# Two graph networks in one kernel: how the relation layers begin

## The diff under test

Five edits, all about how the relation layers begin.

- `x_pad`, `x1` and `rows_0` are laid out by partition, (128, 25 x 128), so that each partition's 25 rows are one run of 12.8 KB; a new table `table_0` holds `pair_0` in the same way for the load into `t.pairs`. `pair_0` is still stored by rows, for the gathers: the last convolution now makes four stores a group.
- SP's loads in layer 0 change order: `src`, `key`, `gbase`, slot keys, spares, rows, table, root and bias, 4 pulls, windows of 2 pairs, W, the other windows, `x1`. Root and bias have a semaphore of their own and are loaded for the next layer right behind the loop of turns.
- `root(l)` stands right behind the turning of the rows on TensorE, ahead of the wait for the new table and of pair 0's slots; on ScalarE `rooted(l)` stands ahead of the first take and the absolute values behind it.
- Bounds are spread over the four steps of pairs 0 to 3, where `apply` stands later. VectorE's `scaling` goes behind the means of these pairs.
- The 15 registers are loaded early: in layer 0 ahead of the turning, for later layers behind the loop of turns of the layer before. ScalarE begins `relations` with an activation that waits for nothing.

```diff
     @block.sync    # relations
-        e.dma_start(t.skey, d["slot_keys"][:, :]).then_inc(s_tb, 16)
         e.dma_start(t.idx, d["src_pt"][:, 0:EDGE_TILES]).then_inc(s_ix, 16)
         e.dma_start(t.key, d["key_pt"][:, 0:EDGE_TILES]).then_inc(s_ky, 16)
-        e.dma_start(t.rows, d["rows_0"].rearrange("(b p) f -> p b f", p=P)).then_inc(s_r0, 16)
-        e.dma_start(t.pairs, d["pair_0"].rearrange("(b p) h f -> p b (h f)", p=P)).then_inc(s_p0, 16)
         e.dma_start(t.gbase, d["gbase"].partition_broadcast(P)).then_inc(s_ky, 16)
+        e.dma_start(t.skey, d["slot_keys"][:, :]).then_inc(s_tb, 16)
         e.dma_start(t.spare[0:1, SPARE_PAD:], ...
+        e.dma_start(t.rows, d["rows_0"].rearrange("p (b f) -> p b f", f=RF)).then_inc(s_r0, 16)
+        e.dma_start(t.pairs, d["table_0"].rearrange("p (b f) -> p b f", f=2 * RF)).then_inc(s_p0, 16)
...
-        weights(0)
+        root_weights(0)
+        for j in range(G_AHEAD):
+            pull(j, slice(j, j + 1))
         e.wait_ge(s_ky, 32)
         windows_of(slice(0, TURN), TURN)
-        for j in range(TP):
+        for j in range(2):
             inverses(j)
-        for j in range(G_AHEAD):
-            pull(j, slice(j, j + 1))
+        weights(0)
+        for j in range(2, TP):
+            inverses(j)
         e.wait_ge(s_tr, 7)
...
+            if not last:       # behind the loop of turns
+                e.wait_ge(s_ab, 3 * l + 3)
+                e.wait_ge(s_rv, 7 * l + 7)
+                root_weights(l + 1)
     @block.tensor
+        n = (HALF + 1) * PIECES
+        e.wait_ge(s_sb, 16)
+        e.load(regs[0:n], t.spare[0:1, SPARE_PAD:SPARE_PAD + n])
         e.wait_ge(s_r0, 16)
...
+        def bounds(l, part):
+            if part == 0:
+                e.wait_ge(s_rv, 7 * l + 7)
                 e.wait_ge(s_on, 1)
                 e.wait_ge(s_ab, 3 * l + 3)
+            for r in range(part * (REL + 1) // PARTS, (part + 1) * (REL + 1) // PARTS):
+                e.matmul(p.psum[:, 3, 0:RF], t.ones, t.absw[:, r * RF:(r + 1) * RF], ...)
...
                     if h and fills:
                         apply(turn, h - 1, BATCH, j % HALF)
+                    elif fills and not last:
+                        bounds(l, j)
...
+            root(l)
             if l:
                 e.wait_ge(s_lo, 7 * l)
             else:
                 e.wait_ge(s_p0, 16)
-                e.wait_ge(s_sb, 16)
-            n = (HALF + 1) * PIECES
-            e.load(regs[0:n], t.spare[0:1, SPARE_PAD:SPARE_PAD + n])
             for c in range(6):
                 quad(0, 0, c)
             spares(0, 0)
-            if l:
-                root(l)
             pairs_of(0, 0, -1, HALF, True)
...
+            if not last:       # behind the loop of turns
+                e.load(regs[0:n], t.spare[0:1, SPARE_PAD:SPARE_PAD + n])
     @block.scalar
+        e.activation(t.first, p.small[:, 0:1], ACT.Copy)
         e.wait_ge(s_tb, 16)
...
+            rooted(l)
             take(0, 0)
-            if l:
-                rooted(l)
+            if not last:
+                absolute(l)
     @block.vector
+            e.wait_ge(s_rv, 7 * l + 7)
+            means(l, 0, 0, HALF, HALF)
             if not last:
                 scaling(l)
-            e.wait_ge(s_rv, 7 * l + 7)
-            means(l, 0, 0, HALF, HALF)
```

More of the change, by code:

```diff
@@ L584, in _ @@
     def _(e):
-        e.dma_start(d["x_pad"].rearrange("(b p) f -> p b f", p=P), t.x).then_inc(s_x, 16)
+        e.dma_start(d["x_pad"], t.x.rearrange("p b f -> p (b f)")).then_inc(s_x, 16)
         e.wait_ge(s_key, 1)
@@ L1135, in gcn_layer @@
     PARTS = (0, 2), (2, GB)
+    SETS = 4
     stays = fast and not last
@@ L2091, in relations @@
         "sources", "keys", "iota", "rows", "pairs", "x1", "ones", "slot_keys", "spare"))
-    s_w = p.sem("weights")
+    s_w, s_wb = p.sem("weights"), p.sem("root_weights")
     s_wi = [p.sem(f"inverses{k}") for k in range(TP)]
@@ L2239, in root @@
                     e.wait_ge(s_rv, 7 * l + c - 1)
+                elif c == 1 and l:
+                    e.wait_ge(s_hi, 7 * l - 4)
+                    e.wait_ge(s_lo, 7 * l - 4)
                 e.matmul(p.psum[:, 2 + c % 2, 0:(b1 - b0) * P], t.root, t.ht[:, b0 * P:b1 * P],
                          start=True, stop=True).then_inc(s_rt, 1)
-            e.wait_ge(s_rv, 7 * l + 7)
-            if l < 2:
+        def bounds(l, part):
+            if part == 0:
+                e.wait_ge(s_rv, 7 * l + 7)
                 e.wait_ge(s_on, 1)
                 e.wait_ge(s_ab, 3 * l + 3)
-                for r in range(REL + 1):
-                    e.matmul(p.psum[:, 3, 0:RF], t.ones, t.absw[:, r * RF:(r + 1) * RF], start=(r == 0), stop=(r == REL))
+            for r in range(part * (REL + 1) // PARTS, (part + 1) * (REL + 1) // PARTS):
+                e.matmul(p.psum[:, 3, 0:RF], t.ones, t.absw[:, r * RF:(r + 1) * RF], start=(r == 0), stop=(r == REL))
+            if part == PARTS - 1:
                 e.matmul(p.psum[:, 3, RF:RF + 1], t.ones, t.absw[:, (REL + 1) * RF:], start=True,
                          stop=True).then_inc(s_bd, 1)
-        root(0)
         for l in range(3):
@@ L2399, in rooted, with absolute @@
                              bias=t.bias).then_inc(s_rv, 1)
-            if l < 2:
-                if l:
-                    e.wait_ge(s_bd, l)
-                e.activation(t.absw[:, 0:REL * RF], t.wr.rearrange("p r o -> p (r o)"), ACT.Abs).then_inc(s_ab, 1)
-                e.activation(t.absw[:, REL * RF:(REL + 1) * RF], t.root, ACT.Abs).then_inc(s_ab, 1)
-                e.activation(t.absw[:, (REL + 1) * RF:], t.bias, ACT.Abs).then_inc(s_ab, 1)
-        rooted(0)
+        def absolute(l):
+            if l:
+                e.wait_ge(s_bd, l)
+            e.wait_ge(s_w, 16 * (l + 1))
+            e.activation(t.absw[:, 0:REL * RF], t.wr.rearrange("p r o -> p (r o)"), ACT.Abs).then_inc(s_ab, 1)
+            e.activation(t.absw[:, REL * RF:(REL + 1) * RF], t.root, ACT.Abs).then_inc(s_ab, 1)
+            e.activation(t.absw[:, (REL + 1) * RF:], t.bias, ACT.Abs).then_inc(s_ab, 1)
         for l in range(3):
@@ L2604, in scratch @@
     make("inverse", (NPAD, REL), F32)
-    make("x_pad", (NPAD, RF), F32)
-    make("x1", (NPAD, RF), F32)
+    make("x_pad", (P, BLOCKS * RF), F32)
+    make("x1", (P, BLOCKS * RF), F32)
     for l in range(4):
```

49 lines of the change are left out of this document (27 added, 22 removed).

## The computation

```
seg = tgt * 16 + type
agg = segment_sum(h[src], seg) / max(count, 1)        # (node, relation, 128)
out = einsum('nrd,rdo->no', agg, W) + h @ root + bias  # three layers, relu after the first two
```

## The kernel as it stood

| | |
|---|---|
| profiled execution | 3430.7 us |
| its span, first to last instruction | 3428.9 us |
| mean granted TensorE clock | 0.957 |
| busy: TensorE, VectorE, ScalarE, GpSimd | 2657.8, 2191.1, 1322.9, 1220.1 us |
| DMA | 313.35 MB, mean 91 GB/s |
| convolutions end, `relations` begins | about 1303 us |
| first gathers of layers 0, 1, 2 | 1323.8, 2034.6, 2735.2 us |

### Its profile

One profiled execution on the slowest core, in us unless ns is written; L12 is line 12 of the kernel. 1 busy time (PEld: TensorE's weight loads), 2 busy tenths in 40 slices (PEclk: granted clock), 3 DMA queues, 4 the chain that ended last, 5 costly groups with the idle time before them and its releaser, 6 DMA issues.

```text
span 3428.9 us, 80954 instructions
## 1 busy us (share of the span) xinstructions
PE 2657.8 (78%) x24551; PEld 1772.1 (52%) x24552; DVE 2191.1 (64%) x7930; ACT 1322.9 (39%) x2936; POOL 1220.1 (36%) x1269
## 2 busy tenths in 40 slices
PE   3337777768899994888888878888888788888887
PEld 1323333335556683555555555556555555555555
DVE  6689999976454463655566656566666556656565
ACT  0149999963222212333333333333333333333332
POOL 3020000000000002555555535555555455555554
PEclk9569999999999997999999999999999999999999
DMA  0011111121110026444444444444444444444443
GB/s 25 20 57 46 44 44 46 43 65 47 32 45 23 10 78 182 115 120 122 122 121 120 120 112 123 122 122 117 122 121 127 124 113 120 122 121 121 121 122 82
DMA packets 240377, 313.35 MB, mean 91 GB/s; under 512 B 41585, under 2 KB 213724, under 8 KB 240268
## 3 DMA queue, kind: packets, MB, share of 16 engines
q1 hardware_dynamic: 199596, 225.59, 24.9%
q0 software_dynamic: 40672, 86.39, 8.6%
HBM read 268.23 MB, written 43.59 MB: 91 GB/s over the span
## 4 chain that ended last, share of the span: by engine, by line
PE 24%; DMA 15%; issue 10%; DVE 4%; another core or an unknown queue 3%; POOL 3%; ACT 1%; DVEq 0%; SPq 0%; POOLq 0%; ACTq 0%
DMA arena<-pair,arena 15%; PE psum L2289 7%; PE psum L2302 7%; PE psum L2313 4%; PE psum L2266 3%; POOL arena L2206 3%; DVE arena L2478 2%; DVE arena L2474 1%; PE psum L2279 1%; DVE arena L2484 1%; PE psum L2240 0%; DVE arena L2514 0%; PE psum L2247 0%; DMA arena<-in_gbase 0%
## 5 line engine op out<-in xcount | busy, mean ns | idle before, releaser
L2206 POOL DMA_INDIRECT arena<-pair,arena x1212 | 1161.8, 959 | 936.8 <-DMA h<-h 360.4
L2484 DVE SCALAR_TENSOR_TENSOR arena<-psum,arena,work 128x304 f32<-128x304 f32 x606 | 427.7, 707 | 701.3 <-DMA h<-h 437.5
L2302 PE MATMUL psum<-arena 128*128 128x304 f16 x3939 | 571.1, 294 | 27.1 <-issue 23.9
L2420 ACT ACTIVATE arena<-psum 128x512 f16<-128x512 f32 x303 | 180.7, 596 | 1037.9 <-remote 757.1
L2289 PE MATMUL psum<-arena 128*128 128x304 f16 x2424 | 370.4, 296 | 207.2 <-DMA arena<-pair,arena 150.0
L2478 DVE TENSOR_SCALAR arena<-arena 128x304 f16<-128x304 f16 x2121 | 482.8, 299 | 0.0
L2302 PEld LDWEIGHTS psum<-arena 128*128 128x128 f16 x3939 | 361.5, 98 | 207.0 <-issue 92.3
L2266 PE MATMUL psum<-arena 128*32 128x256 f16 x7272 | 361.4, 278 | 120.9 <-issue 109.4
L2417 ACT ACTIVATE arena<-psum 128x1024 f16<-128x1024 f32 x303 | 309.3, 1021 | 321.8 <-DMA h<-h 173.6
L2289 PEld LDWEIGHTS psum<-arena 128*128 128x128 f16 x2424 | 213.3, 98 | 346.2 <-issue 246.0
L2313 PE MATMUL psum<-arena 128*128 128x152 f32 (+1 forms) x2496 | 376.8, 296 | 6.4 <-DVE arena L2484 5.8
(11 more groups left out here) (288 smaller groups left out, 3224.4 us busy)
## 6 DMA issues: line engine op xcount, KB each, us to landing
work<-inverse SPq DMA_DIRECT2D x606, 152.0 KB
arena<-pull SPq DMA_DIRECT2D x303, 224.0 KB
pull<-rows SPq DMA_DIRECT2D x101, 224.0 KB
arena<-pair,arena POOLq DMA_INDIRECT x1212
h<-work SPq DMA_DIRECT2D x8, 640.0 KB
h<-h POOLq DMA_DIRECT2D x8, 640.0 KB, 6.9
pair<-arena SPq DMA_DIRECT2D x12, 256.0 KB
x_pad<-arena SPq DMA_DIRECT2D x1, 1600.0 KB, 7.2
```

What stands on the lines that cost most here:

```text
L2206: e.indirect_dma_start(out=t.msg[:, j, k].rearrange("p h f -> p (h f)"), out_offset=None, in_=d[f"pair_{l}"].rearrange("n h f -> n (h f)") ...
L2302: m = e.matmul(p.psum[:, 1, 0:KEYS], t.smsg[:, j % 2, tile, half, :], t.soh[:, j % 2, tile, :], start=(tile == 0 and half == 0), stop=(til ...
L2484: e.scalar_tensor_tensor(t.agg[h % 2][:, :, k % BATCH, :], p.psum[:, k % 2, 0:KEYS].rearrange("p (r w) -> p r w", r=REL), t.back[:, l:l + ...
```

## A guess before measuring

No engine is full: gather latency going round in two interleaved chains bounds each layer, so only beginnings count. Gains of 7.0 + 5.2 + 2.0 = 14.2 us from 3430.4 give 3416, own range 3410 to 3421, stated range 3406 to 3424.

## Measured

The kernel now needs 0.72% less time.

The changed kernel takes 3407.57 us (median of 4 runs, 3401.57 to 3412.13) where the kernel before takes 3430.22 (4 runs): a ratio of 0.9928 (95% interval 0.9913 to 0.9942), 22.7 us. Measured once more, it was 3409.09 against 3431.92, 0.9935 (0.9921 to 0.9949). The forecast was a gain of 14.2, 3416; rival 1 had 21.2. Of the three places the third, layer 2, gained nothing that can be told.

A forecast was written before the change was run, and what follows sets the result against it.

The forecast's parts named there:

- rival 1: Long runs and a warm array: faster tables, no half clock, earlier gathers; gain 21.2 us, 3409; chance 0.18.
- Order of loads: Layer 0: picks made before the rows land; gbase and ScalarE's table load leave the path, turned chunks emptied as they come.
- New end of the path: Layer 0: root weights behind both tables now decide; root products start at 1324.0 instead of 1326.49, 2.5 us earlier.
- Layout, "I take 0.5": Layer 0 tables: runs of 12.8 KB instead of 512 bytes, worth up to 2.0 us, taken as 0.5; root at 1323.5.
- Root at 8.63: Layer 0: root products take 8.63 us, emptied 9.2 after their start, at 1332.7.
- Bounds leave the front: Layer 0: first sums at 1335.5, 12.2 us earlier; with a stall and a bounds quarter, pair 0's second sum 9.7 earlier.
- Steps 1 to 3 and the half clock, 2.7 off: Layer 0: bounds in later steps cost 1.2 us and the 1.2 GHz clock 1.5, leaving a gain of 7.0.
- Layer 1: Gathers decide; first sums 9.0 us earlier, less 1.8 for slow clock and 2.0 for bounds: gain 5.2 (3 to 8).
- Layer 2: Gathers decide, no bounds; first sums 3.4 us earlier, pair 1 2.5, less 1 for clock: gain 2.0 (0.5 to 4).
- Edits at nothing: Register load behind the loop (1.6 us hidden), scaling, early root weights, x_pad's store and layout-only stages: no cost.
- 2, 3 and 4: Steps eat the gain, 3424 (0.15); long runs hold gathers up, 3422 (0.06); W lands too late, 3438 (0.03).
- rival 4: Layer 0: W, behind pulls and windows, lands too late and stops TensorE in step 0; slower, 3438; chance 0.03.

The follow-up runs named there:

- gbase_late: The changed kernel with gbase and spares loaded behind both tables again and the first register load behind root: 3416.4 us, 7.3 slower.
- short_runs: The changed kernel with tables laid out by row again, in runs of 512 bytes and without table_0: 3410.4 us.
- root_behind: The changed kernel with root products of layers 1 and 2 behind the first slots again: 3408.4 us.
- bounds_block: The changed kernel with all 34 bounds products in one block behind root again, absolute values ahead of the first take: 3418.9 us, 9.8 slower.
- short_root_first: The changed kernel with tables by row again (512-byte runs), and root weights and bias loaded ahead of both tables: 3408.2 us.

## Review

### Why the prediction was right and wrong

In means over the executions whose layer is unedited (two of before; of the changed kind five for layer 0, six for layer 1, eight for layer 2), layer 0 is 17.8 us shorter (forecast 7.0; counted from the first load, as here, 7.9, since it had 0.9 for a later start), layer 1 7.9 (5.2), layer 2 0.2 (2.0), and the stage begins about 1.0 later. That makes 24.9, 2 more than the medians' 22.7, within the scatter of single executions.

So the term that failed is layer 0, by 9.9 us. Up to pair 0's second sum it is 4.5 (15.1 earlier, forecast 10.6): the path to root's start, the layout at 0.5 and root at 8.63. Behind it, it is 5.4: 2.7 were taken off for the steps and the clock, and 2.7 more were gained.

- *Which beginnings, and by what they count: right*, to some 2 us. A layer's length follows its first pairs.
- *Order of loads: right*, and the table load is off the path. gbase_late prices it at 7.3 together with the register load, 3.4 of it. (ScalarE's 29.67 us of waiting reach back into the stage before; 17.5 of them lie in this one. The sum does not use them.)
- *New end of the path: wrong.* The sum went by bytes at 291 GB/s to the root weights, 1323.5. In after the DMA engines moved more, with the same full share (the columns are those of the earlier trace rows):

```profile
1312.00:1316.00 4.00, 1.41 (x7) 1.41 (x8) 1.72 (x9) 0.26 (x1) 3.05 (x4) 0.50 1.04 437
1316.00:1320.00 4.00, 4.00 (x20) 3.79 (x18) 0.00 (x0) 2.73 (x5) 3.09 (x4) 0.50 0.98 349
...
1314.60:1320.20 5.60, 5.59 (x25) 5.18 (x25) 0.00 (x0) 3.18 (x6) 4.25 (x5) 0.50 1.00 369
1321.00:1327.00 6.00, 6.00 (x14) 2.16 (x14) 0.00 (x0) 3.61 (x6) 0.91 (x1) 1.00 1.05 315
```

  Root did not wait for its weights. It began 0.15 us behind the last emptied chunk (1320.82), 5.4 us earlier than before in the mean; the forecast, counted from the first load, had 3.9.
- *Layout, "I take 0.5": the step that failed first.* It was bounded by 331 GB/s, 0 to 2.0. With the same bytes the table alone landed 4.2 earlier (gbase_late against before). The sign, 5.22 us that SP spent in one issue, stood in the trace of before and was not read. In short_runs, without the new layout, first sums come 4.2 later: root starts 2.0 later and, at a mean granted clock of 0.69, lasts 2.1 longer.
- *Root at 8.63: wrong.* The duration was carried over from a stretch at a mean granted clock of 0.68. In after TensorE stood only 0.78 us between turning and root; the last row above shows 1.00, the 2.4 GHz level. Root took 6.2 in all eight executions that stood 0.8 to 1.3 us there, and 7.7 in root_behind, which stood 1.9, at a mean granted clock of 0.78. It is the warm array of rival 1, which had no price for it in root.
- *Bounds leave the front: right.* From root's end to the first sums 12.6 us became 2.5, a gain of 10.1; the forecast's 12.2, less 3.0 for root's start, is 9.2, and bounds_block gives 9.2 back. The stall of 1.1 and the quarter of 1.4 came as 1.40 and 1.13.
- *Steps 1 to 3 and the half clock, 2.7 off: wrong in layer 0.* The granted clock was 1.00 from 1329.7 to 1336.0, and pair 3's second sum was 14.1 us earlier where pair 0's was 15.1, so the steps cost 1. (The 2.96 us of the earlier trace rows stood at a mean granted clock of 0.62, between the two levels.) By the end the layer had 17.8. Of the last 3.7 the cause stays open: against one execution of before the gain goes from 12.4 at pair 3 to 19.1, against the other from 15.7 to 16.4.
- *Layer 1: the mechanism right, the size low.* First sums moved by 12.0 us instead of 9.0: they ran 2.5 to 3.2 behind the start of pair 0's last gather, not 4.6, and the mean of two executions of before is 1.2 later than the one that was read. 4.1 were given back, where 3.8 were forecast; the low clock did come here (0.71 in the mean from 2020.8 to 2026.0; pair 0's first sums took 2.21, against 1.21 in layer 0). What I did not see is that the parts cover each other: load or root alone can go back at no cost that the medians show, bounds cannot.
- *Layer 2: the forecast too high.* First sums come 5.4 earlier (forecast 3.4), pair 1's second sum 2.1, and the layer is only 0.2 shorter. That the second chain's gathers hold it is argued, not tested; the rest is within the scatter.
- *Edits at nothing: right*, though TensorE's load behind the loop took 3.58, not 1.6: it was done at 1991.1, as the last gathers came in. The table_0 store was 0.9; the 1.0 measured is inside the scatter of the stage's begin, 1303.5 to 1306.7 in nine executions.
- *Rivals.* 2, 3 and 4 did not come: W landed at 1328.2, before ScalarE was free for it at 1329.95, and the gathers of pairs 2 and 3 beside x1 took 5.0 us from the last issue to the sums, as later in the loop. short_root_first shows rival 4's mechanism, though: W behind held issues costs pair 0 some 5 us. That rival 1's 21.2 lies near the 22.7 is partly luck: it had faster tables and gathers, but nothing for root's clock, and its warm clock did not come in layer 1.

### What to carry to other kernels

Read the duration of DMA issues on the issuing engine's queue, not only bytes: here a table in many short runs moved at 291 GB/s where long runs moved at 349 to 437, and every load behind it came later. A duration read in a stretch at a low clock is no price for the same work once its wait is gone. And where several pieces stand in a row against one landing, an edit's worth depends on which others are done: the same register load was worth 10 us alone and, by the medians, nothing after the rest.

### Not expected

- One SP issue took 3.8 to 6.5 us with runs of 512 bytes in the queue, and 0.4 to 0.7 right behind tables with runs of 12.8 KB.
- A register load of 15 registers behind the loop of turns took 3.58 us and that of 24 in the loop 1.62.
- ScalarE's first take of a layer started 2.7 to 4.6 us late in two kernels for a releaser that the profile does not name.
